# A mixture of experts inside a pipelined attention kernel: gate multiply and sum in one VectorE step, with part of the schedule moved

### Which function is being tuned?

```python
def _L1_ffn_ref(x, router_w, router_b, expert_w, expert_b):
    router_probs = jax.nn.softmax(x @ router_w + router_b, axis=-1)
    top_p, top_i = jax.lax.top_k(router_probs, K)              # K = 2 of E = 8
    top_p = top_p / jnp.sum(top_p, axis=-1, keepdims=True)
    expert_out = jnp.einsum('bnd,edc->bnec', x, expert_w) + expert_b
    gathered = jnp.take_along_axis(expert_out, top_i[..., None], axis=2)
    return jnp.einsum('bnk,bnkc->bnc', top_p, gathered)
...
    x = x + _L0_conv_ref(_gn(x), L0_conv_weight, L0_conv_bias)
    t = _to_tokens(x)
    t = t + _L1_attn_ref(_ln_t(t), ...)
    t = t + _L1_ffn_ref(_ln_t(t), ...)
    x = _from_tokens(t, x)
```

### What does the change do?

VectorE takes an expert job with four steps, each of which multiplies one expert's 128 columns by its gate and adds them to `mixed`; GpSimd's `mix` is gone. Expert jobs, gate transposes and biases get other groups. The normalisation of the next image goes from groups 58 to 60 to groups 1 to 3 of the next step, half of the token normalisation from 55 to 4, the start of the cosines from 62 and 1 to 6 to groups 12 to 16 (GpSimd's angles go there too), and other work is split or moved within 42 to 63. Two tables of the expert ranking become bf16.

```diff
-    jobs += [(43, "finish", "turn_gates", 0, 0)]
-    jobs += [(44 + i, "finish", "expert_bias", i, 0) for i in range(2)]
+    jobs += [(45, "finish", "turn_gates", 0, 0)]
+    jobs += [(47 + 2 * i, "finish", "expert_bias", i, 0) for i in range(2)]
     jobs += [(at, "finish", "expert", n // 2, n % 2)
-             for n, at in enumerate((46, 47, 48, 49, 52, 53, 54, 55, 56, 57, 58, 59, 61, 62, 63))]
+             for n, at in enumerate((43, 44, 46, 48, 52, 53, 54, 55, 56, 57, 58, 59, 61, 62, 63))]
...
-        ahead_of = sb("ahead_of", [128, BLOCKS, EXPERTS, EXPERTS])
-        tied = sb("tied", [128, BLOCKS, EXPERTS, EXPERTS])
+        ahead_of = sb("ahead_of", [128, BLOCKS, EXPERTS, EXPERTS], BF16)
+        tied = sb("tied", [128, BLOCKS, EXPERTS, EXPERTS], BF16)
...
-            def mix(base, where, blk):
-
-
-                pool.wait_ge(job_taken, base + (where["expert", blk, 1] + 1))
-                pair = gated[:, blk % 2, :, :]
-                link(nc.gpsimd.tensor_tensor(pair[:, 0, :], pair[:, 0, :], pair[:, 1, :], ALU.add))
-                link(nc.gpsimd.tensor_tensor(pair[:, 0, 0:256], pair[:, 0, 0:256], pair[:, 0, 256:512], ALU.add))
-                link(nc.gpsimd.tensor_tensor(pair[:, 0, 0:128], pair[:, 0, 0:128], pair[:, 0, 128:256], ALU.add))
-                nc.gpsimd.tensor_tensor(mixed[:, blk, :], mixed[:, blk, :], pair[:, 0, 0:128],
-                                        ALU.add).then_inc(mixed_ready, 1)
...
+                    make_angle(keyed, keyed_phase, 0)
+                    make_angle(keyed, keyed_phase, 1)
                     bias_residuals(keyed, keyed_phase, 0)
                     bias_residuals(keyed, keyed_phase, 1)
...
-                elif kind == "expert" and j == 0:
-                    before_that(mixed_ready, BLOCKS * at + (i - 1))
+                if kind in ("expert", "expert_bias"):
+
+                    dve.wait_ge(job_taken, base + number)
...
                 elif kind == "expert":
-                    taken(nc.vector.tensor_tensor(
-                        gated[:, i % 2, j, :].rearrange("p (a c) -> p a c", a=4), by_token,
-                        gates_unscaled[:, i, 4 * j:4 * j + 4].unsqueeze(2).broadcast_to([128, 4, C]), ALU.mult))
+
+                    for e in range(4 * j, 4 * j + 4):
+                        last = nc.vector.scalar_tensor_tensor(mixed[:, i, :], by_token[:, e - 4 * j, :],
+                                                              gates_unscaled[:, i, e:e + 1], mixed[:, i, :],
+                                                              ALU.mult, ALU.add)
+                        if e < 4 * j + 3:
+                            link(last)
+                    taken(last)
...
-                        for part, at in enumerate((1, 2, 4, 6, 11, 17, 18, 19, 20, 23, 24), 1):
+                        if group == 4:
+                            normalise(0, keyed, 1, tokens[keyed_kept], normed[keyed_kept]).then_inc(normed_ready, 1)
+                        for part, at in enumerate((12, 12, 13, 14, 16, 17, 17, 18, 19, 20, 23, 24)):
                             if group == at:
                                 cosine_part(part, keyed)
...
-                        if group in (54, 55):
-                            normalise(0, conv, group - 54, tokens[kept], normed[kept]).then_inc(normed_ready, 1)
...
+                        if group == 61:
+                            normalise(0, conv, 0, tokens[kept], normed[kept], range(0, 2))
                         if group == 62:
-                            cosine_part(0, conv)
-                    if "pre" in stages and 58 <= group < 61:
-                        normalise_image(pre, group - 58)
+                            normalise(0, conv, 0, tokens[kept], normed[kept], range(2, 4)).then_inc(normed_ready, 1)
+
+                        if 1 <= group < 4 and not (isinstance(step, int) and conv == 0):
+                            normalise_image(conv, group - 1)
```

More of the change, by code:

```diff
@@ L180, in conv_hybrid @@
         is_earlier = sb("is_earlier", [128, EXPERTS, EXPERTS])
+        is_earlier16 = sb("is_earlier16", [128, EXPERTS, EXPERTS], BF16)
         extremes = sb("extremes", [128, 3, 2])
@@ L238, in conv_hybrid @@
         hidden = sb("hidden", [128, CHUNKS, HALF])
-        gated = hidden[:].rearrange("p (n j) t -> p n j t", n=2)
         w_hidden_rest = scratch[0:FEATURES, 0, :].rearrange("p (a f) -> p a f", a=2)
@@ L312, in conv_hybrid @@
         gates_ready, gate_parts_ready = sem("gates_ready"), sem("gate_parts_ready")
-        mixed_ready = sem("mixed_ready")
         image_stored = sem("image_stored")
@@ L408, in step_program @@
                     move_keys(1)
[L409 to L413, removed]
+                if "conv" in stages and ("pre" in stages or "attend" not in stages):
+                    sp.wait_ge(job_taken, base + where["conv", 1, 6] + 1)
                     sp.dma_start(image[:], x[step + OFFSET["pre"], :, :]).then_inc(image_loaded, 16)
@@ L511, in job @@
                     else:
-                        pe.wait_ge(mixed_ready, BLOCKS * at + 4 * i + 4)
+                        taken("expert", 4 * i + 3, 1)
                     source = {"turn_tokens": normed3, "image": mixed}
@@ L711, in step_program @@
                 finish, keyed, conv, pre = (step + OFFSET[stage] for stage in ("finish", "keys", "conv", "pre"))
[L712 to L715, removed]
+                finish_phase, keyed_phase = ((phase + OFFSET[stage]) % UNROLL for stage in ("finish", "keys"))
                 if "finish" in stages:
@@ L732, in step_program @@
                     layer_rstd(3, finish, 1)
-                if "finish" in stages:
-                    mix(base, where, 0)
                 if "conv" in stages:
                     layer_rstd(0, conv, 0)
-                if "finish" in stages:
-                    mix(base, where, 1)
-                if "conv" in stages:
                     layer_rstd(0, conv, 1)
+                if "attend" in stages:
+                    layer_rstd(1, step, 0)
                 if "pre" in stages:
@@ L745, in step_program @@
                                             ALU.pow).then_inc(group_rstd_ready, 1)
[L746 to L758, removed]
                 pool.sem_clear(pool_step)
@@ L813, in channel_moments, with group_moments @@
                     link(nc.vector.bn_aggr(channel_stats[:], pixel_stats[:].rearrange("p a s -> p (a s)")))
-            def group_moments():
+            def group_moments(part):
+                means, spreads = (turned_stats[:, n, :].rearrange("p (g c) -> p g c", c=GROUP_CHANNELS) for n in range(2))
+                if part == 1:
+                    link(nc.vector.tensor_tensor(deviation[:], deviation[:], deviation[:], ALU.mult))
+                    link(nc.vector.tensor_tensor(deviation[:], deviation[:], spreads, ALU.add))
+                    link(nc.vector.tensor_reduce(group_sums[:, 1, :], deviation[:], axis=AX.X, op=ALU.add))
+                    link(nc.vector.tensor_scalar(group_sums[:, 1, :], group_sums[:, 1, :], 1.0 / GROUP_CHANNELS, None,
+                                                 ALU.mult))
+                    link(nc.vector.tensor_copy(spread_stats[:].rearrange("p v (g c) -> p (v g) c", c=GROUP_CHANNELS),
+                                               group_sums[:].rearrange("p v g -> p (v g)").unsqueeze(2)
+                                               .broadcast_to([C, 16, GROUP_CHANNELS])))
+                    nc.vector.transpose(group_stats[:].rearrange("p v c -> p (v c)"),
+                                        spread_stats[:].rearrange("p v c -> p (v c)")).then_inc(group_stats_ready, 1)
+                    return
                 link(nc.vector.tensor_copy(spread_stats[:], channel_stats[:].unsqueeze(2).broadcast_to([C, 2, 32])))
@@ L820, in group_moments @@
                                          spread_stats[:].rearrange("p v c -> p (v c)")))
-                means, spreads = (turned_stats[:, n, :].rearrange("p (g c) -> p g c", c=GROUP_CHANNELS) for n in range(2))
                 link(nc.vector.tensor_reduce(group_sums[:, 0, :], means, axis=AX.X, op=ALU.add))
@@ L826, in group_moments @@
                                              ALU.subtract))
[L827 to L835, removed]
             def normalise_image(at, part):
@@ L858, in token_moments, with normalise @@
                     last.then_inc(stats_ready[layer], 1)
-            def normalise(layer, at, half, source, target):
+            def normalise(layer, at, half, source, target, quarters=range(4)):
                 dve.wait_ge(rstd_ready[layer], 2 * at + (half + 1))
-                for blk in range(4 * half, 4 * half + 4):
+                for blk in range(4 * half + quarters.start, 4 * half + quarters.stop):
                     last = nc.vector.tensor_scalar(target[:, blk, :], source[:, blk, :], token_stats[:, layer, blk, 0:1],
@@ L962, in rank_experts @@
                     nc.vector.tensor_tensor(ahead_of[:], other, own, ALU.is_gt)
```

(61 more changed lines are left out.)

### Where does the old version spend its time?

How to read it: one execution, slowest core, us unless ns; L and a number is a source line. 1 busy time by engine, 2 the same in 40 slices (tenths; PEclk the granted TensorE clock), 3 DMA queues, 4 the chain that set the end, 5 groups by cost and what they waited for, 6 DMA issues and landing times.

```text
span 4497.7 us, 89727 instructions
## 1 busy us (share of the span) xinstructions
PE 4128.3 (92%) x32580; PEld 1307.7 (29%) x32580; DVE 3407.3 (76%) x7788; ACT 3899.4 (87%) x4129; POOL 1888.1 (42%) x2058
## 2 busy tenths in 40 slices
PE   1899999999999999999999999999999999999994
PEld 0222233333223333223332222332223333223222
DVE  6368787778877777888777787777787777787655
ACT  0799999989989989899999989998899999999990
POOL 1124443344443344443345444345444345454324
PEclk7999999999999999999999999999999999999996
DMA  2011111101111101111101111101111101111100
GB/s 58 20 38 48 43 39 48 39 29 43 48 34 48 45 24 43 48 34 48 46 22 43 48 34 48 47 22 42 48 34 48 48 29 35 48 40 37 43 15 10
DMA packets 82297, 176.00 MB, mean 39 GB/s; under 512 B 6288, under 2 KB 7640, under 8 KB 81856
## 3 DMA queue, kind: packets, MB, share of 16 engines
q1 hardware_dynamic: 79568, 169.24, 11.6%
q10 hardware_dynamic: 2288, 0.92, 0.1%
HBM read 86.18 MB, written 83.89 MB: 38 GB/s over the span
## 4 chain that ended last, share of the span: by engine, by line
PE 60%; DVE 19%; ACT 12%; issue 6%; POOL 1%; DMA 1%; SPq 0%; DVEq 0%; ACTq 0%; POOLq 0%
PE sums_acc L476 26%; ACT probs L636 12%; PE scores L456 9%; PE bank L503 8%; PE bank L567 7%; PE bank L551 6%; DVE normed_of L864 3%; DVE hidden L1083 2%; DVE normed L864 1%; PE bank L517 1%; DVE turned L1062 1%; DVE tokens_of L1060 1%; PE bank L529 1%; DVE normed L997 1%; DVE context L1018 1%
## 5 line engine op out<-in xcount | busy, mean ns | idle before, releaser
L636 ACT ACTIVATE probs<-scores 128x1024 f32<-128x1024 f32 x4096 | 3897.7, 1035 | 483.5 <-PE scores L456 432.9
L476 PE MATMUL sums_acc<-probs,values 128*32 128x512 f32 x16384 | 2102.5, 604 | 1.0 <-DVE sums L1009 0.7
L456 PE MATMUL scores<-queries,keys 32*128 32x512 f16 x8192 | 809.6, 385 | 61.5 <-ACT probs L636 41.1
L686 POOL TENSOR_TENSOR hidden<-hidden 128x512 f32<-128x512 f32 x256 | 353.9, 1382 | 1039.4 <-DVE hidden L1083 1039.4
L476 PEld LDWEIGHTS sums_acc<-probs,values 128*32 128x32 f32 x16384 | 365.2, 108 | 625.6 <-issue 553.7
L661 POOL TENSOR_TENSOR variance<-token_stats,eps 128x4 f32<-128x4 f32 x256 | 103.0, 403 | 1055.1 <-DVE token_stats L856 1055.1
L567 PE MATMUL bank<-w_expert,normed 128*128 128x512 f16 x1500 | 414.1, 385 | 105.3 <-DVE hidden L1083 64.6
L456 PEld LDWEIGHTS scores<-queries,keys 32*128 32x128 f16 x8192 | 206.0, 91 | 934.7 <-ACT probs L636 591.6
L1083 DVE TENSOR_TENSOR hidden<-bank,gates_unscaled 128x512 f32<-128x512 f32 x500 | 343.2, 686 | 163.4 <-PE bank L567 148.8
L503 PE MATMUL bank<-padded,w_conv 128*128 128x512 f16 x1674 | 417.2, 389 | 50.0 <-DVE padded L847 50.0
L864 DVE TENSOR_SCALAR normed<-attended,token_stats,rstd 128x128 f32<-128x128 f32 x512 | 200.0, 453 | 120.9 <-POOL rstd L663 120.9
(11 more groups left out here) (208 smaller groups left out, 4100.9 us busy)
## 6 DMA issues: line engine op xcount, KB each, us to landing
key_rows<-turned SPq DMA_DIRECT2D x128, 256.0 KB
query_rows<-turned SPq DMA_DIRECT2D x128, 256.0 KB
keys<-key_rows SPq DMA_DIRECT2D x128, 256.0 KB
queries<-query_rows SPq DMA_DIRECT2D x128, 256.0 KB
image<-in_x SPq DMA_DIRECT2D x32, 512.0 KB, 3.6
out_image<-image_out SPq DMA_DIRECT2D x32, 512.0 KB, 3.0
sums<-in_conv_w SPq DMA_DIRECT2D x1, 576.0 KB, 5.3
probs<-in_expert_w SPq DMA_DIRECT2D x1, 512.0 KB, 7.7
```

The costliest lines, as they stand in the source:

```text
L456: last = nc.tensor.matmul(scores[pair % 3][:, head % 2 * HALF:(head % 2 + 1) * HALF], keys[rows, quad, 128 * blk:128 * (blk + 1)], queries ...
L476: last = nc.tensor.matmul(sums_acc[STRIP * head:STRIP * (head + 1), :], values[:, blk, 8 * (quad // 2) + 2 * head + quad % 2, :], probs[:, ...
L636: nc.scalar.activation(probs[:, at % RING, :], scores[at % 3][:, :], ACT.Exp, scale=SCORE_SCALE).then_inc(probs_ready, 1)
L686: link(nc.gpsimd.tensor_tensor(pair[:, 0, :], pair[:, 0, :], pair[:, 1, :], ALU.add))
```

### How fast was the old version?

| | before |
|---|---|
| median of 3 launches | 4516.88 us (4497.1 to 4516.94) |
| profiled execution | 4499.47 us, span 4497.7 us |
| TensorE busy | 4128.3 us (92%) |
| ScalarE busy | 3899.4 us (87%) |
| VectorE busy | 3407.3 us (76%), 7788 instructions |
| GpSimd busy | 1888.1 us (42%), 2058 instructions |
| mean granted TensorE clock | 0.98 of full speed |
| chain that ended last | PE 60%, DVE 19%, ACT 12%, issue 6% |

### What did the forecast say?

TensorE and ScalarE were taken to share the bound, waiting for VectorE in the expert stretch; 2 to 4 us more per step over 31 steps, about 95 us, gave 4610 us, between 4470 and 4720.

### Faster or slower?

The kernel now needs 1.2% more time.

The changed kernel takes 4568.96 us (4563.95 to 4570.08) against 4516.91 us: ratio 1.0124, 95% interval 1.0095 to 1.0152. The profiled executions differ by more, 4568.2 against 4497.7 us of span, because the one of before was among its fastest (4497.1 to 4517.93 us).

The account below looks back on a forecast made before the run.

Parts of the forecast that it names:

- VectorE's added steps: Expert takes: one 686 ns multiply becomes four dependent steps, 0.7 to 0.85 us more, 16 times a step: 11 to 14 us.
- the VectorE time that goes: Slots 43 to 0: without GpSimd's adds and their contention, with work moved earlier, some 12 us of VectorE time less.
- the loop: Expert slots, job, take, next job: 0.8 us matmuls, 1.4 take, 0.15 signalling; at least 2.35 us, about 2.8 in busier slots.
- the take: VectorE's emptying of an expert job's bank: four steps of 0.3 to 0.37 us each, 1.3 to 1.5 us a take.
- the prediction's offset: Slots 43 to 0: some 12 us of VectorE time removed against 11 to 14 added, so VectorE's load hardly falls.
- 2 to 4 us a step in the expert slots: Over the 16 expert slots of a step, the longer loop was to add 2 to 4 us.
- the start of a step: Cosines crowded into groups 12 to 20 may add a little; the lighter start gives a little back.
- the 5 us of waiting: Stretch with the expert jobs: TensorE and ScalarE wait for VectorE through the one bank, about 5 us lost each step.
- the forecast of about 95: Whole launch: the added time per step, times 31 steps, was to make about 95 us.
- The way to the other side: Expert slots: four steps fit under TensorE's 1.3 us of attention work, about 4420 us; faster by over 0.5% had 0.2.
- The moved work as a rival: Start of a step: the experiments' rival theory that work moved there causes the loss; no chance given.

### Why was the prediction right, and which terms were off?

**The main cause.** The kernel is slower because VectorE's take of an expert job, for which the next job on the one PSUM bank has to wait, grew from one multiply of 0.69 us to four dependent steps, 1.51 us together. This happens 16 times a step. In the stretch from the first expert take of a step to the end of the last, VectorE with the short take had only some 11 us of 42.6 to spare. On the same plan and without GpSimd's adds, the kernel took 4340.8 us with the single multiply, 4340.6 us with two of the four steps and 4569.0 us with all four: the long take costs 228 us.

**The sum.** The moved plan (the new places of the jobs and of VectorE's work) with the old take and GpSimd's adds took 4441.1 us, 76 less than before. Without the adds it took 4340.8, another 100 less, and with the long take in their place 4569.0, 228 more. That these three make +52 follows from how the runs are built; they are prices in this order and on the new plan. On the old plan, the long take in place of the old one and the adds cost 98 us (4615.1 us), on the new plan 128.

**Direction and mechanism: right.** The prediction set VectorE's added steps (11 to 14 us a step) against the VectorE time that goes (some 12 us), and laid the loss on the loop: product by TensorE, take by VectorE, next product, all on the one PSUM bank. Its terms were good: the take measured 1.51 us where 1.3 to 1.5 were forecast, the loop 2.42 us where 2.35 was the least, and 2.67 us where VectorE also had the group statistics (2127.40 to 2130.07), forecast as 2.8. The runs bear out the loop as the larger part of a step's loss. When the bank was given back after two of the four steps, and VectorE did the other two on a tile in SBUF, the kernel took 4504.5 us, 64 less than the whole change. A step took 135.23 us, so 1.6 of the 2.84 us that it had lost came back, and the groups with the expert jobs were shorter than before (52.0 against 53.5 us).

**The added work is dearer than the loop.** Of the 228 us that the long take costs, 164 stay when the bank is given back early. In that run VectorE goes through a slot of 2.23 us without a rest and is busy for 43.5 of the 48.8 us of the stretch, against 31.2 of 42.6 with the single multiply: its steps, the moments of the tokens and the next take stand in one queue. That this did not slow the kernel further is because the plan and the vanished adds gave back about as much, 176 us, 27 of them in the start-up. So the prediction's offset held roughly, though it priced neither side in the kernel's time.

**Where in the step: partly luck.** One step of each kernel, cut where TensorE begins the scores of a group (us, median of the steady steps; groups 43 to 2 of the next step hold the expert jobs):

| groups | before | after | old take, adds, new plan | old take, no adds, new plan | long take, old plan | bank given back early |
|---|---|---|---|---|---|---|
| 43 to 2 | 53.5 | 54.4 | 48.0 | 47.7 | 56.6 | 52.0 |
| 3 to 25 | 45.1 | 47.0 | 49.7 | 47.0 | 45.2 | 47.8 |
| 26 to 42 | 35.4 | 35.4 | 35.4 | 35.4 | 35.4 | 35.4 |

The prediction laid its 2 to 4 us a step in the expert slots and put the start of a step at about nothing. The sum met 2.84 us (133.99 to 136.83), but only 0.9 of it lie in the expert groups; 1.9 lie in groups 3 to 25. In the expert groups the new plan takes 5.8 us off without the long take and the adds, close to the 5 us of waiting that the prediction saw there, and the long take puts 6.7 back. In groups 3 to 25 the moved work makes TensorE wait for the padded image and for the turned features, some 0.6 and 1 us a step, where it waited for neither in a steady step before.

**A term that the prediction lacked.** The mean step grew by 3.0 us, times 31 steps 93 us: the forecast of about 95. The launch lost less. The profiled spans differ by 70.5 us, because the first scores come 26.2 us earlier (102.43 against 128.65 us): the change also sends earlier for the second image, for which VectorE had stood 26.10 us. The end, from the last image's scores on, is 3.7 us longer. No term of the prediction had this. The median of before lies another 19 us above its profiled span, which brings the measured difference to 52 us; in which part of the kernel these 19 us lie, no trace shows.

**What the adds cost.** The 100 us hold for the new plan. There the adds of the last block run into the start of the next step: with them TensorE waited 51.7 us in the launch for the padded image and 57.6 for the turned features, without them 36.2 and 28.4 (17.9 for the image fall in the start-up in either). How much of this is contention and how much GpSimd's lateness was not tried. That the adds slow VectorE beside them, the trace before shows: four normalisations of one form took 1.11 us with GpSimd idle and 3.08 beside its adds. The Trainium skill, "SBUF — State Buffer", "Who interferes with whom", says that a VectorE instruction in a two-port mode contends with GpSimd, as one with two SBUF inputs does with GpSimd's reads, and that the second to issue blocks until the first is done. The two times agree with that; whether the block lasts a whole instruction they do not show.

**The way to the other side.** The prediction named it: if the four steps fitted under TensorE's 1.3 us of attention work, the time would fall to about 4420 us. They took 1.51 us and did not fit. With a take of 0.74 us (two of the four steps) TensorE's waits for it do go, from 137.4 to 3.4 us in the launch, and the kernel took 4340.6 us.

**The moved work as a rival.** As the cause of the loss it falls: without it, the long take made the kernel slower still (4615.1 us), and with it alone the kernel was 76 us faster than before. It does cost its waits at the start of a step. An attempt to take them away, with the cosines two groups earlier, ended at 4597.0 us, because VectorE then waited 2.63 us for GpSimd's angles with a convolution untaken.

### What carries over to other kernels?

Before work goes from a helper engine to the engine that empties a shared bank, price it in that engine's queue: each split step pays its fixed cost again, and what the helper's contention gives back must exceed it. Test a plan and a new instruction form apart, for here the plan gained 76 us and the new take hid it. Look at the start-up apart from the steady steps: 27 of these 76 us were one load sent earlier. When a loop of two engines looks like the limit, free the shared buffer early without taking the work away: what does not come back is load, not waiting.

### What did the runs show of the hardware?

Four steps over 128 elements took 1.51 us where one multiply over 512 took 0.69, and half of them 0.74: a multiply-and-add with one PSUM input and a factor per partition cost 349 ns at 128 elements and 732 ns at 512. A step that read SBUF in place of PSUM took 352 ns, no less. The ranking's multiply over 512 elements went from 0.68 to 0.42 us with both inputs and the output in bf16, while its comparisons, which read float32 and write bf16, stayed at 0.68. It gave no time here: groups 26 to 42, in which the ranking runs, took 35.4 us before and after.
